# Layernorm statistics: the squares taken of the raw input, the variance corrected by the squared mean

## The chip, the cores and the metric

The kernel runs on one Trainium2 chip, as one program on all 8 of its cores. Each core has half of one of the four sequences. The metric is the device time of the slowest core in microseconds; it was 4414.04 us (median of 2 runs, 4406.3 and 4421.78) before the change.

## The reference

What is computed is a macaron layer: half a feed-forward layer, an attention layer, and half a feed-forward layer again, each on a layernorm of the running `x` (4 sequences, 4096 tokens, 1024 channels, float32).

```python
def _layernorm(x, axis=-1, eps=1e-5):
    m = jnp.mean(x, axis=axis, keepdims=True)
    v = jnp.var(x, axis=axis, keepdims=True)
    return (x - m) / jnp.sqrt(v + eps)

x = x + 0.5 * ffn(_layernorm(x), W_r, W_k, W_v, mu_r, mu_k)
x = x + attn(_layernorm(x), Wq, bq, Wk, bk, Wv, bv, Wo, bo)
x = x + 0.5 * ffn(_layernorm(x), W_r, W_k, W_v, mu_r, mu_k)
```

`ffn` mixes each token with the one before it (`xr`, `xk`), and gives `sigmoid(xr W_r) * (relu(xk W_k)^2 W_v)`. `attn` has 16 heads of 64 channels; a token sees its own chunk of 10 tokens and 25 tokens to the left.

## The kernel before

A core works through its 2048 tokens in four passes (q0 to q3) of 512 output tokens, with some tokens on either side: 560 columns in all, which are kept as two halves of 280 columns (h0, h1). Channels lie on the partitions, in 8 chunks of 128. `X` is the running activation in float32, `T` a float32 work tile, and every matmul operand is split into two bf16 tiles, high and low (`bfAh`/`bfAl`, `bfBh`/`bfBl`), so that a product takes three bf16 matmuls (L528: 24 matmuls, called a group below, for one 128x280 output over the 8 chunks).

Weights are split once at the start into a DRAM scratch by all of DVE, ACT and the queues, and later loaded 4 MB at a time into one of two slots (`wsl`, L364, on POOL's queue).

A pass has three layernorms (first FFN, attention, second FFN), each done by half: 6 half-layernorms in a pass, 24 in the program. One half-layernorm is `emit_ln_half` (L394 on). Its steps, in the order in which they are issued:

- L406: 8 float32 matmuls against a column of 1/1024 give the mean as one row in `misc`; L410 (DVE) copies it to the row `m32`; L412 (PE) spreads it over 128 partitions into `bca`; L414 (DVE) copies that to `mb_sb`.
- L417 (DVE) subtracts it: `T = X - mean`, all 8 chunks in one instruction ("tsub").
- For each of the 8 chunks: L425 (ACT) squares the chunk of `T` into a float32 buffer (`dtmp` and `xtmp` in turn), L428 (ACT) casts that to `bfBh`, L430 (DVE) writes the remainder to `bfBl`. Dependences are tracked by a half's whole tile, so a cast of L428 waits for the L430 of the chunk before it.
- L439: 16 matmuls sum both parts over the channels to the variance, one row in `misc`; L444 (DVE) copies it to `v32`; L446 and L449 (ACT) turn it into `exp(-0.5 ln(v + eps))`; L452 (PE) spreads it; L454 (DVE) copies that; L457 (DVE) multiplies `T` by it. Then come the token mixes (L485 to L518) or, for attention, the split into `bfAh`/`bfAl` (L466, L468).

Each engine has one in-order queue, and waits are semaphores. The order is written by `weave`: the steps of a half-layernorm are taken in turn, and before each of its four matmul steps (L406, L412, L439, L452) some background groups are issued, with their evictions. With 16 groups in the background two groups stand first, and two stand ahead of each matmul step; the rest follow. For the third layernorm's half 0 the background is the tail of attention (some 120 short steps, 21 ahead of each matmul step).

Of the kernel before, what the change touches and what calls it, by code (L numbers as in the profile page):

```python
# [9 lines left out]
ALU = mybir.AluOpType  # L10
# [130 lines left out]
def build_nc(stop_after=None):  # L141
# [20 lines left out]
    T = A("T", [128, NCH * P], F32)  # L162
# [21 lines left out]
    m32 = A("m32", [1, P], F32)  # L184
    v32 = A("v32", [1, P], F32)
# [43 lines left out]
    def st(eng, emit, r=(), w=(), dma=False, note=""):  # L229
        if _cap[0] is not None:  # L230
            _cap[0].append((eng, emit, r, w, dma, note))
            return None
        return pr.step(eng, emit, r=r, w=w, dma=dma, note=note)
# [69 lines left out]
    def init_v(v):  # L303
# [25 lines left out]
       r=["mu"], w=["mu"])  # L329
    st("vector", lambda v: v.tensor_tensor(out=bvl[:, :], in0=bvs[:, :], in1=bvh[:, :], op=ALU.subtract),  # L330
       r=["bv32", "bvh"], w=["bvl"])
# [41 lines left out]
    def chs(buf, ci, a, b):  # L373
        return buf[:, ci * P + a:ci * P + b]
# [17 lines left out]
    def sview(buf, a, b):  # L392
        return buf.ap().rearrange("p (c t) -> p c t", c=NCH)[:, :, a:b]

    def emit_ln_half(src, sres_base, hh, passlbl, want_hl=False):
        lbl = "%s.h%d" % (passlbl, hh)
        a, b = hh * HALF, (hh + 1) * HALF
        rT = "T%d" % hh
        rAh, rAl = "bfAh%d" % hh, "bfAl%d" % hh
        rBh, rBl = "bfBh%d" % hh, "bfBl%d" % hh  # L400
        rsrc = sres_base + "%d" % hh

        def mmm(t):
            ins = None
            for ci in range(NCH):
                ins = t.matmul(misc[0:1, 0:HALF], onemf[:, :], chs(src, ci, a, b),  # L406
                               start=(ci == 0), stop=(ci == NCH - 1))
            return ins
        st("tensor", mmm, r=[rsrc, "consts"], w=["misc"], note=lbl + " mean mm")
        st("vector", lambda v: v.tensor_copy(out=m32[:, a:b], in_=misc[0:1, 0:HALF]),  # L410
           r=["misc"], w=["m32" + str(hh)], note=lbl + " mean ev")
        st("tensor", lambda t: t.matmul(bca[:, 0:HALF], onecf[0:1, :], m32[:, a:b], start=True, stop=True),  # L412
           r=["m32" + str(hh), "consts"], w=["bca"], note=lbl + " mean bc")
        st("vector", lambda v: v.tensor_copy(out=mb_sb[:, a:b], in_=bca[:, 0:HALF]),  # L414
           r=["bca"], w=["mb" + str(hh)], note=lbl + " mb ev")

        st("vector", lambda v: v.tensor_tensor(  # L417
            out=sview(T, a, b), in0=sview(src, a, b),
            in1=mb_sb.ap()[:, a:b].unsqueeze(1).broadcast_to([128, NCH, b - a]), op=ALU.subtract),
           r=[rsrc, "mb" + str(hh)], w=[rT], note=lbl + " tsub")  # L420

        for ci in range(NCH):
            sqb = dtmp2[hh] if ci % 2 == 0 else xtmp2[hh]
            rsb = ("dtmp%d" % hh) if ci % 2 == 0 else ("xtmp%d" % hh)
            st("scalar", lambda s, _ci=ci, _b=sqb: s.activation(out=_b[:, :], in_=chs(T, _ci, a, b),  # L425
                                                                func=AF.Square),
               r=[rT], w=[rsb], note=lbl + " sq%d" % ci)
            st("scalar", lambda s, _ci=ci, _b=sqb: s.copy(out=chs(bfBh, _ci, a, b), in_=_b[:, :]),  # L428
               r=[rsb], w=[rBh], note=lbl + " sqh%d" % ci)
            st("vector", lambda v, _ci=ci, _b=sqb: v.tensor_tensor(out=chs(bfBl, _ci, a, b), in0=_b[:, :],  # L430
                                                                   in1=chs(bfBh, _ci, a, b), op=ALU.subtract),
               r=[rsb, rBh], w=[rBl], note=lbl + " sql%d" % ci)

        def mmv(t):
            first = True
            ins = None
            for ci in range(NCH):
                for bb in (bfBh, bfBl):
                    ins = t.matmul(misc[32:33, 0:HALF], onem[:, :], chs(bb, ci, a, b),  # L439
                                   start=first, stop=(ci == NCH - 1 and bb is bfBl))  # L440
                    first = False
            return ins
        st("tensor", mmv, r=[rBh, rBl, "consts"], w=["misc"], note=lbl + " var mm")
        st("vector", lambda v: v.tensor_copy(out=v32[:, a:b], in_=misc[32:33, 0:HALF]),  # L444
           r=["misc"], w=["v32" + str(hh)], note=lbl + " var ev")
        st("scalar", lambda s: s.activation(out=v32[:, a:b], in_=v32[:, a:b], func=AF.Ln,  # L446
                                            bias=epsap[0:1, :], scale=1.0),
           r=["v32" + str(hh), "consts"], w=["v32" + str(hh)], note=lbl + " lnv")
        st("scalar", lambda s: s.activation(out=v32[:, a:b], in_=v32[:, a:b], func=AF.Exp,  # L449
                                            bias=0.0, scale=nhalf[0:1, :]),  # L450
           r=["v32" + str(hh), "consts"], w=["v32" + str(hh)], note=lbl + " expv")
        st("tensor", lambda t: t.matmul(bca[:, 0:HALF], onecf[0:1, :], v32[:, a:b], start=True, stop=True),  # L452
           r=["v32" + str(hh), "consts"], w=["bca"], note=lbl + " r bc")
        st("vector", lambda v: v.tensor_copy(out=mb_sb[:, a:b], in_=bca[:, 0:HALF]),  # L454
           r=["bca"], w=["mb" + str(hh)], note=lbl + " rb ev")

        st("vector", lambda v: v.tensor_tensor(  # L457
            out=sview(T, a, b), in0=sview(T, a, b),
            in1=mb_sb.ap()[:, a:b].unsqueeze(1).broadcast_to([128, NCH, b - a]), op=ALU.mult),
           r=["mb" + str(hh)], w=[rT], note=lbl + " ln mul")  # L460
        if hh == 0 and not want_hl:
            st("vector", lambda v: v.tensor_copy(out=lncol.ap().unsqueeze(2),
                                                 in_=sview(T, HALF - 1, HALF)),
               r=[rT], w=["lncol"], note=lbl + " lncol")
        if want_hl:
            st("scalar", lambda s: s.copy(out=sview(bfAh, a, b), in_=sview(T, a, b)),  # L466
               r=[rT], w=[rAh], note=lbl + " ln hi")
            st("vector", lambda v: v.tensor_tensor(out=sview(bfAl, a, b), in0=sview(T, a, b),  # L468
                                                   in1=sview(bfAh, a, b), op=ALU.subtract),
               r=[rT, rAh], w=[rAl], note=lbl + " ln lo")  # L470
# [345 lines left out]
    def lnmix(hh, phase, want_hl=False):  # L816
        emit_ln_half(X, "X", hh, phase + " ln", want_hl=want_hl)
        if not want_hl:
            emit_mixes_half(hh, phase)

    if stop_after is not None:
        for g in phaseW_groups:
            replay(g)
        for q in range(NPASS):
            lbl = "q%d" % q
# [35 lines left out]
    else:  # L861
        prev_kv = None
        for q in range(NPASS):
            lbl = "q%d" % q
# [125 lines left out]
```

How the kernel before makes its waits and increments, by code:

```python
        def body(eng_obj, ename):  # L95
# [12 lines left out]
                if s.dma:  # L108
                    lane, use = s.seq
                    if use > 1:
                        sem = dsems[ename][lane]
                        k = id(sem)
                        if need.get(k, (None, -1))[1] < 16 * (use - 1):
                            need[k] = (sem, 16 * (use - 1))
                for k in sorted(need, key=lambda q: -need[q][1]):
                    sem, val = need[k]
                    if wm.get(k, 0) < val:
                        eng_obj.wait_ge(sem, val)
                        wm[k] = val
                last = s.emit(eng_obj)
                if s.dma:
                    lane, use = s.seq
                    last.then_inc(dsems[ename][lane], 16)
                else:
                    last.then_inc(sems[ename], 1)
            if ename == "sync" and dcnt["sync"]:
                for lane in range(self.NLANE):
                    n_uses = (dcnt["sync"] - lane + self.NLANE - 1) // self.NLANE
                    if n_uses:
                        eng_obj.wait_ge(dsems["sync"][lane], 16 * n_uses)
```

## Time and profile before

| | us |
|---|---|
| median of 2 runs | 4414.04 (4406.3 to 4421.78) |
| the profiled execution, whole | 4419.3 |
| its span, slowest core (core 0) | 4417.4 |
| spans of the other cores | 4392.0 to 4408.7 |
| PE busy (matmuls) | 3431.6, 78% of the span |
| DVE busy | 1474.8, 33% |
| ACT busy | 1065.5, 24% |
| mean granted TensorE clock, core 0 | 0.754 |

### The profile page before, as it was taken

The numbers are of one execution on the slowest core, as the hardware profiler recorded it, in microseconds if no ns is written. First come the engines' busy times: TensorE is split into PE (matmuls) and PEld (weight loads), VectorE is DVE, ScalarE is ACT, GpSimd is POOL, SyncE is SP. The second block draws the span as 40 slices with busy tenths as digits, with TensorE's granted clock in tenths as the row PEclk, the third lists the DMA queues.
The fourth block names the chain that finished last, engine by engine and source line by source line (L and its number), as shares of the span: only waits on it lengthen the run. The fifth ranks groups of instructions, "written<-read, shape, count | busy, mean of one in ns | idle before, by whom it ended". The sixth has DMA issues, their size and how long they took to land.

```text
span 4417.4 us, 71172 instructions; the slowest of 8 cores (4392.0 to 4417.4 us)
## 1 busy us (share of the span) xinstructions
PE 3431.6 (78%) x27248; PEld 2319.6 (53%) x27248; DVE 1474.8 (33%) x2937; ACT 1065.5 (24%) x2297; POOL 286.3 (6%) x412
## 2 busy tenths in 40 slices
PE   0037899996677899997676789998777798999677
PEld 0025555655555654665464555564554565565456
DVE  3422323334232223334413232333433232333431
ACT  2322212223223222222322222222222222222331
POOL 2311000001111000000201000000111100000010
PEclk6568986656888896656798898566787799665679
DMA  7650101001121211000112010100203010100021
GB/s 232 207 193 39 77 39 40 2 2 66 50 80 45 105 44 40 2 2 1 77 58 99 39 77 39 41 2 1 77 39 118 39 77 39 40 2 2 1 77 58
DMA packets 48767, 250.65 MB, mean 57 GB/s; under 512 B 12593, under 2 KB 28977, under 8 KB 43314
## 3 DMA queue, kind: packets, MB, share of 16 engines
q0 software_dynamic: 14720, 197.14, 11.3%
q1 hardware_dynamic: 33714, 48.96, 4.0%
q8 instruction: 223, 3.65, 0.3%
q14 instruction: 110, 0.90, 0.1%
HBM read 208.33 MB, written 37.75 MB: 56 GB/s over the span
## 4 chain that ended last, share of the span: by engine, by line
PE 66%; DVE 12%; DMA 10%; ACT 6%; issue 5%; POOL 1%; DVEq 0%; ACTq 0%; SPq 0%; POOLq 0%
PE gp L528 22%; PE sb L528 12%; PE sb L671 6%; PE pv L766 6%; PE misc L734 4%; PE sb L668 3%; PE sb L605 2%; PE gp L605 2%; PE misc L406 2%; DMA wsl<-sc_wfv 2%; PE misc L439 2%; DVE bfBl L430 2%; DMA y<-X 2%; ACT bfBh L428 2%; PE bca L751 2%
## 5 line engine op out<-in xcount | busy, mean ns | idle before, releaser
L528 PE MATMUL gp<-bfAh,wsl 128*128 128x280 bf16 (+2 forms) x4096 | 689.9, 277 | 216.5 <-DMA wsl<-sc_wfr 127.8
L528 PEld LDWEIGHTS gp<-bfAh,wsl 128*128 128x128 bf16 x4096 | 383.9, 101 | 310.7 <-issue 234.2
L528 PE MATMUL sb<-bfAh,wsl 128*128 128x280 bf16 x2560 | 481.6, 290 | 81.5 <-DMA wsl<-sc_wfv 53.1
L528 PE MATMUL gp<-bfAl,wsl 128*128 128x280 bf16 (+2 forms) x2048 | 543.8, 277 | 0.0
L528 PE MATMUL sb<-bfAl,wsl 128*128 128x280 bf16 x1280 | 371.3, 290 | 0.0
L528 PEld LDWEIGHTS sb<-bfAh,wsl 128*128 128x128 bf16 x2560 | 254.3, 100 | 153.5 <-issue 92.4
L668 PE MATMUL sb<-msb,idt 128*128 128x128 bf16 x832 | 229.6, 276 | 95.5 <-DVE qbl L640 63.7
L691 DVE TENSOR_TENSOR el<-e,eh 128x384 bf16<-128x384 f32 (+1 forms) x160 | 80.8, 505 | 588.9 <-ACT eh L688 588.9
L528 PE MATMUL gp<-aeh,wsl 128*128 128x128 bf16 (+1 forms) x2560 | 233.1, 231 | 16.0 <-DVE ael L787 11.0
L528 PE MATMUL sb<-bfBh,wsl 128*128 128x280 bf16 x1024 | 197.3, 295 | 59.2 <-ACT katmp L554 59.2
L528 PE MATMUL gp<-bfBh,wsl 128*128 128x280 bf16 x1024 | 197.5, 295 | 56.5 <-ACT katmp L554 56.5
L766 PE MATMUL pv<-eh,vth 128*64 128x128 bf16 (+2 forms) x832 | 238.4, 288 | 0.0
L734 PE MATMUL misc<-eh,ones 128*1 128x128 bf16 (+2 forms) x832 | 192.6, 258 | 57.6 <-DVE rb L755 27.9
L766 PE MATMUL pv<-eh,vtl 128*64 128x128 bf16 (+2 forms) x832 | 232.6, 281 | 0.0
L766 PE MATMUL pv<-el,vth 128*64 128x128 bf16 (+2 forms) x832 | 232.5, 281 | 0.0
L671 PE MATMUL sb<-qbh,bfBl 64*128 64x128 bf16 (+2 forms) x832 | 229.5, 276 | 0.0
L671 PE MATMUL sb<-qbl,bfBh 64*128 64x128 bf16 (+2 forms) x832 | 229.2, 275 | 0.0
L528 PE MATMUL gp<-ael,wsl 128*128 128x128 bf16 (+1 forms) x1280 | 228.8, 230 | 0.0
L528 PEld LDWEIGHTS gp<-bfAl,wsl 128*128 128x128 bf16 x2048 | 206.0, 102 | 39.5
L439 PE MATMUL misc<-bfBh,onem 128*1 128x280 bf16 x192 | 75.5, 401 | 194.4 <-DVE bfBl L430 78.1
L671 PE MATMUL sb<-qbh,bfBh 64*128 64x128 bf16 (+2 forms) x832 | 214.8, 258 | 0.0
L528 PEld LDWEIGHTS gp<-aeh,wsl 128*128 128x128 bf16 x2560 | 204.3, 108 | 15.7 <-issue 14.7
(176 smaller groups left out, 6016.1 us busy)
## 6 DMA issues: line engine op xcount, KB each, us to landing
wsl<-sc_wfr POOLq DMA_DIRECT2D x8, 4096.0 KB, 15.2
wsl<-sc_wfk POOLq DMA_DIRECT2D x8, 4096.0 KB, 16.5
wsl<-sc_wfv POOLq DMA_DIRECT2D x8, 4096.0 KB, 12.5
wsl<-sc_wak POOLq DMA_DIRECT2D x4, 4096.0 KB, 13.1
wsl<-sc_wav POOLq DMA_DIRECT2D x4, 4096.0 KB, 13.4
wsl<-sc_wq POOLq DMA_DIRECT2D x4, 4096.0 KB, 13.0
wsl<-sc_wo POOLq DMA_DIRECT2D x4, 4096.0 KB, 12.7
X<-x SPq DMA_DIRECT2D x8, 1120.0 KB, 5.9
```

Of the source, the lines that this page charges most:

```text
L406: ins = t.matmul(misc[0:1, 0:HALF], onemf[:, :], chs(src, ci, a, b), start=(ci == 0), stop=(ci == NCH - 1))
L428: st("scalar", lambda s, _ci=ci, _b=sqb: s.copy(out=chs(bfBh, _ci, a, b), in_=_b[:, :]), r=[rsb], w=[rBh], note=lbl + " sqh%d" % ci)
L430: st("vector", lambda v, _ci=ci, _b=sqb: v.tensor_tensor(out=chs(bfBl, _ci, a, b), in0=_b[:, :], in1=chs(bfBh, _ci, a, b), op=ALU.subtract ...
L439: ins = t.matmul(misc[32:33, 0:HALF], onem[:, :], chs(bb, ci, a, b), start=first, stop=(ci == NCH - 1 and bb is bfBl))
L528: ins = t.matmul(out_ap, wap(slot, reg, ci, d0, dn), rhs, start=first, stop=(ci == NCH - 1 and j == 2))
L605: t.matmul(_bank[0:_tsz, 0:512], bb[:, ci * P + _t0:ci * P + _t0 + _tsz], wap(_slot, reg, ci, _dh * 512, 512), start=first, stop=False)
L668: t.matmul(sb[_par][0:128, p * 128:(p + 1) * 128], idt[:, :], mbuf[:, p * 128:(p + 1) * 128], start=(p == 0), stop=False)
L671: t.matmul(sb[_par][0:tp, p * 128:p * 128 + sz], kb[p0:p0 + 64, _pr * P + ws + off:_pr * P + ws + off + tp], qb[p0:p0 + 64, _pr * 256 + qo ...
L691: v.tensor_tensor(out=elb[:, 0:npc], in0=e32b[:, 0:npc], in1=ehb[:, 0:npc], op=ALU.subtract)
L734: ins = t.matmul(misc[r0p:r0p + 1, 384:384 + _sz], ones[0:tp, 0:1], ee[0:tp, _par * 384 + p * 128:_par * 384 + p * 128 + _sz], start=first ...
L751: t.matmul(bca[0:64, 0:_sz], onecf[0:1, 0:64], _rsb[:, 0:_sz], start=True, stop=True)
L766: ins = t.matmul(pv[_bk][64 * par:64 * par + 64, 0:_sz], vb[0:tp, ti * E + 64 * hq:ti * E + 64 * hq + 64], ee[0:tp, par * 384 + p * 128:pa ...
```

## The change

The squares are taken of the input (`src`, which is `X`) in place of the centred `T`; their mean over the channels is then E[x²], and two DVE instructions on the row of 280 numbers turn it into the variance: the mean is squared in place (`msq`), and subtracted (`vcorr`). They stand between the copy of the row out of PSUM (L444) and the logarithm. The subtraction L417 stays as it is, since `T` is still needed for the normalized value.

```diff
-            st("scalar", lambda s, _ci=ci, _b=sqb: s.activation(out=_b[:, :], in_=chs(T, _ci, a, b),
+            st("scalar", lambda s, _ci=ci, _b=sqb: s.activation(out=_b[:, :], in_=chs(src, _ci, a, b),
                                                                 func=AF.Square),
-               r=[rT], w=[rsb], note=lbl + " sq%d" % ci)
+               r=[rsrc], w=[rsb], note=lbl + " sq%d" % ci)
...
         st("vector", lambda v: v.tensor_copy(out=v32[:, a:b], in_=misc[32:33, 0:HALF]),
            r=["misc"], w=["v32" + str(hh)], note=lbl + " var ev")
+        st("vector", lambda v: v.tensor_tensor(out=m32[:, a:b], in0=m32[:, a:b],
+                                               in1=m32[:, a:b], op=ALU.mult),
+           r=["m32" + str(hh)], w=["m32" + str(hh)], note=lbl + " msq")
+        st("vector", lambda v: v.tensor_tensor(out=v32[:, a:b], in0=v32[:, a:b],
+                                               in1=m32[:, a:b], op=ALU.subtract),
+           r=["v32" + str(hh), "m32" + str(hh)], w=["v32" + str(hh)], note=lbl + " vcorr")
```

No engine's order changes but for the two new instructions; what changes is what the squares wait for. ACT's queue where the squares of the second layernorm's half 0 (pass 0) begin, before:

```order
L559 CAST bfAh<-katmp 128x280 [waits sem_scalar]
L425 ACTIVATE dtmp<-T 128x280 [waits sem_vector]
L428 CAST bfBh<-dtmp 128x280 [waits sem_scalar]
L425 ACTIVATE xtmp<-T 128x280
L428 CAST bfBh<-xtmp 128x280 [waits sem_scalar,sem_vector]
```

The same place after the change (lines behind the insertion are 6 higher):

```order
L565 CAST bfAh<-katmp 128x280 [waits sem_scalar]
L425 ACTIVATE dtmp<-X 128x280
L428 CAST bfBh<-dtmp 128x280 [waits sem_scalar]
L425 ACTIVATE xtmp<-X 128x280
L428 CAST bfBh<-xtmp 128x280 [waits sem_scalar,sem_vector]
```

The first square no longer waits for DVE; the second cast (`bfBh<-xtmp`) still does, for the first remainder L430. DVE's queue behind the variance's matmuls, before (`katmp` and `X` are evictions of background groups):

```order
L561 TENSOR_TENSOR bfAl<-katmp,bfAh 128x280 [waits sem_scalar,sem_vector]
L444 COPY v<-misc 1x280 [waits sem_tensor]
L566 SCALAR_TENSOR_TENSOR katmp<-gp,T 128x280 [waits sem_vector,sem_tensor]
L570 TENSOR_TENSOR X<-X,katmp 128x280 [waits sem_vector]
L566 SCALAR_TENSOR_TENSOR katmp<-gp,T 128x280 [waits sem_vector,sem_tensor]
```

The same place after the change:

```order
L567 TENSOR_TENSOR bfAl<-katmp,bfAh 128x280 [waits sem_scalar,sem_vector]
L444 COPY v<-misc 1x280 [waits sem_tensor]
L446 TENSOR_TENSOR m<-m 1x280
L449 TENSOR_TENSOR v<-v,m 1x280 [waits sem_vector]
L572 SCALAR_TENSOR_TENSOR katmp<-gp,T 128x280 [waits sem_tensor]
L576 TENSOR_TENSOR X<-X,katmp 128x280 [waits sem_vector]
L572 SCALAR_TENSOR_TENSOR katmp<-gp,T 128x280 [waits sem_vector,sem_tensor]
```

Two instructions on one row stand between the copy of the variance and the next eviction; nothing else moved.

## Rows read from the trace of the kernel before

**Rows 1.** PE's waits: us in total, times, longest us, whole span, core 0.
```profile
PE gp L528 <- DMA wsl<-sc_wfr: 127.8, 2, 118.4
PE misc L439 <- DVE bfBl L430: 78.1, 5, 47.5
PE sb L668 <- DVE qbl L640: 63.7, 12, 13.0
...
PE misc L439 <- ACT katmp L557: 59.4, 7, 8.8
...
PE misc L439 <- ACT T L551: 57.0, 8, 7.7
...
PE bca L452 <- ACT v L449: 30.7, 1, 30.7
```

**Rows 2.** DVE timeline, second LN of pass 1: start us, us, work, [idle<-releaser].
```profile
1494.85 0.44 DVE L414 COPY mb_sb<-bca 128x280 f32<-128x280 f32 x1
1495.39 2.49 DVE L417 TENSOR_TENSOR T<-X,mb_sb 128x2240 f32<-128x2240 f32 x1
1499.03 0.45 DVE L430 TENSOR_TENSOR bfBl<-dtmp,bfBh 128x280 bf16<-128x280 f32 x1 [1.15 <-ACT bfBh L428]
...
1506.88 0.45 DVE L430 TENSOR_TENSOR bfBl<-xtmp,bfBh 128x280 bf16<-128x280 f32 x1 [0.67 <-ACT bfBh L428]
...
1511.69 0.44 DVE L444 COPY v<-misc 1x280 f32<-1x280 f32 x1 [0.81 <-PE misc L439]
```

**Rows 3.** ACT timeline, same half-LN; the last row is pass 2's.
```profile
1493.95 0.42 ACT L559 CAST bfAh<-katmp 128x280 bf16<-128x280 f32 x1
1497.98 0.44 ACT L425 ACTIVATE dtmp<-T 128x280 f32<-128x280 f32 x1 [3.60 <-DVE T L417]
1498.50 0.42 ACT L428 CAST bfBh<-dtmp 128x280 bf16<-128x280 f32 x1
...
1514.13 0.53 ACT L449 ACTIVATE v<-v,nhalf 1x280 f32<-1x280 f32 x1
...
2317.97 0.53 ACT L449 ACTIVATE v<-v,nhalf 1x280 f32<-1x280 f32 x1
```

**Rows 4.** PE timeline, same half-LN; the last two are pass 2's and 3's.
```profile
1507.69 0.39 PE L439 MATMUL misc<-bfBh,onem 128*1 128x280 bf16 x1 [8.37 <-ACT katmp L557]
...
1511.52 0.65 PE L528 MATMUL sb<-bfAh,wsl 128*128 128x280 bf16 x2
...
1517.77 0.73 PE L452 MATMUL bca<-v,onecf 1*128 1x280 f32 x2
...
2320.89 0.73 PE L452 MATMUL bca<-v,onecf 1*128 1x280 f32 x2
...
3442.90 0.39 PE L439 MATMUL misc<-bfBh,onem 128*1 128x280 bf16 x1 [6.08 <-ACT T L551]
```

**Rows 5.** Timeline of DVE, PE and ACT, third LN's half 0, pass 1.
```profile
2047.91 0.45 DVE L430 TENSOR_TENSOR bfBl<-xtmp,bfBh 128x280 bf16<-128x280 f32 x1 [0.95 <-ACT bfBh L428]
...
2048.90 0.27 PE L668 MATMUL sb<-msb,idt 128*128 128x128 bf16 x1 [12.71 <-DVE qbl L640]
...
2074.73 0.44 DVE L444 COPY v<-misc 1x280 f32<-1x280 f32 x1 [1.10 <-PE misc L439]
...
2075.88 0.53 ACT L449 ACTIVATE v<-v,nhalf 1x280 f32<-1x280 f32 x1
2076.32 0.55 ACT L680 ACTIVATE e<-sb,nb,sc 128x256 f32<-128x256 f32 x1
...
2080.28 0.20 PE L734 MATMUL misc<-eh,ones 128*1 128x48 bf16 x1 [0.51 <-DVE rb L755]
```

**Rows 6.** Windows: us, busy us (instructions) by engine, granted clock, DMA, GB/s.
```profile
1507.60:1511.50 3.90, 3.81 (x16) 1.88 (x16) 0.90 (x2) 1.70 (x5) 0.00 (x0) 0.50 0.95 405
...
3442.80:3446.80 4.00, 3.90 (x17) 1.95 (x18) 0.00 (x0) 0.04 (x1) 0.00 (x0) 0.50 0.00 0
```

**Rows 7.** Groups of instructions by line: busy us, mean ns of one | idle before.
```profile
L490 DVE TENSOR_TENSOR xtmp<-T,lncol 128x1 f32<-128x1 f32 x32 | 20.5, 639 | 0.0
```

## The prediction, made before the changed kernel ran

> **What bounds the kernel now.** I read the waits of PE first, because PE is busy for 78% of the span and almost everything else hangs on it: which of its idle times do the changed lines end? The variance matmuls L439 have three entries [rows 1]: 78.1, 59.4 and 57.0 us in 20 waits. The longest, 47.5 us, belongs to the first half-layernorm of the program, where the weights are still being split. Without it the sum is 78.1 - 47.5 + 59.4 + 57.0 = 147.0 us in 19 waits, 7.7 us each. The other five of the 24 are that first one and the four in which a tail of attention is the background (third layernorm, half 0).
>
> The names behind the arrows differ, so I looked at one of these waits in the timelines, on three engines [rows 2 to 4]. DVE copies the spread mean at 1494.85, runs the subtraction L417 from 1495.39 to 1497.88, and then stands idle for 1.15 us until the first remainder L430 at 1499.03. In between ACT, which had been idle for 3.60 us since 1494.37, squares at 1497.98 and casts at 1498.50. From then on there is one remainder in 1.12 us (1499.03 to 1506.88 are seven steps), since each cast waits for the remainder before it. The last ends at 1507.33, and PE starts 0.36 us later. So the name "ACT katmp L557" in that row of PE is not the cause: that instruction is a background eviction that ran meanwhile, and the last remainder of DVE ended the wait, as it did in the five that are named so. PE had run out of its two background groups 8.37 us earlier.
>
> Next I read how the variance travels to L452. L444 starts at 1511.69, and the exponential L449 ends at 1514.13 + 0.53 = 1514.66. PE takes L452 at 1517.77 without an idle time, because it had two background groups to run since 1511.52. This path therefore has 3.11 us to spare here; the least of the 19 is the one of pass 2, with 2318.50 to 2320.89, 2.4 us. The waits agree: L452 waited once in the program, 30.7 us, in the first half-layernorm [rows 1].
>
> **The squares.** In the new kernel the first square needs only `X`, and ACT is free at 1494.37. Square and cast (0.44 and 0.42 us) are done by about 1495.4, while DVE is still at L417. But the first remainder stands behind L417 on DVE's queue, so it cannot start before 1497.88. It starts there instead of at 1499.03. What is gained is the bubble of 1.15 us, less a few hundredths for the hand-over: I take 1.1 us. It is not the 2.49 us of L417, and it is not the whole 3.60 us that ACT idled. The seven steps of 1.12 us after it stay, as casts and remainders wait for each other as before. PE is idle at that time in all 19 cases, so each gives back 1.1 us: 19 x 1.1 = 20.9 us. Bounds: 1.0 (a hand-over of 0.15 us) and 1.25 (the remainder overlapping the end of L417), so 19.0 to 23.8 us.
>
> **The two added instructions.** The trace has no float32 product of two rows of 1x280. The nearest is the copy L444 on the same row, 0.44 us [rows 2]; the copy L414 on 128 partitions takes 0.44 us too, so one partition gets no discount. `msq` need not wait for anything and follows L444 directly (0.45 us); `vcorr` waits for `msq`, and such a pair has 0.54 us from start to start (L414 to L417). The logarithm is therefore late by 0.45 + 0.54 = 1.0 us; bounds 0.9 (two bare durations) and 1.4 (0.64 each, the slow 128x1 instruction of the trace, and the 0.1 between them [rows 7]). The Trainium skill says the same of the engine ("VectorE: DVE Perf Modes", section "The DRAIN you can't avoid"): a DVE instruction holds up the next until its pipe is empty, and what counts is how many there are, not the waits between them. By that rule alone, read without the timeline, 24 x 2 instructions would eat all that the squares give. The rows show where they stand, and that decides.
>
> In the 19 cases the 1.0 us lies beside PE's two background groups, whose cover is 2.4 us at the least: cost nothing. DVE has no work there (its next eviction comes after 1515). If that cover were gone, each would cost up to 1.0 us, 19 us in all.
>
> In the four with attention behind them it is otherwise [rows 5]. Their squares also stop PE: 12.71 us, until the remainder at 2047.91 lets DVE go on to the attention's `qbl` and PE to L668 (four such waits, most of the 63.7 us in rows 1). So 1.1 us is gained in each, 4.4 us. But behind L444 at 2074.73 the two activations end at 2076.41, ACT's next work is attention's exponential L680 at 2076.32, and PE is waiting for what follows from it at 2080.28. There the 1.0 us goes straight through: 4.0 lost. Net -0.4 us; bounds -4.4 (the delay doesn't show) and +1.2 (1.4 us lost in each).
>
> The first half-layernorm gains and loses nothing: PE waits 118.4 us afterwards for the first weights, which come when the splitting is done [rows 1].
>
> **Sum.** 20.9 + 0.4 = 21.3 us less than the profiled execution's 4419.3 us: 4398.0 us. That execution lies 5.3 us above the median of the runs, 4414.04; against the median the forecast is 4414.0 - 21.3 = 4392.7, rounded 4393 us, or -0.5%. A change of under about 2% either way can hardly be told from none in this kernel's measurement, so this counts as "same".
>
> **Rivals.**
>
> *Nothing is gained (4414 us).* Either the first remainder does not start earlier, since ACT has some other wait ahead of its first square, or the row's path has lost its cover and 1.0 us comes back in each of the 23. Against the first: ACT's row shows nothing between 1494.37 and 1497.98, and the square no longer has a wait. Against the second: the cover of 2.4 us. By this the sum is 0 to -23 x 0.1 = -2 us. Chance 0.14.
>
> *PE keeps its clock (4357 us).* After 8.37 us of idle PE runs the variance matmuls at 0.50 of its clock, 1.2 GHz, 0.24 us apart ((1511.52 - 1507.69) / 16). At 1.00 they would take half, so 1.9 us could be had in each of 19 if the shorter gap no longer cost the clock: 36 us more, 4393 - 36 = 4357. Against it: a gap of 6.08 us was followed by the same 0.50 [rows 4, 6], and the new gaps will mostly be 6.1 to 7.6 us; only that one would become 5.0. The Trainium skill ("TensorE: Matmul & The Clock Gate", section "HAM oscillation — how this bites in real kernels") also has idle gaps drop the clock; by it too these would not be spared. Chance 0.06.
>
> *Slower (4424 us).* The row's path outgrows its cover because small DVE instructions can be slow: one on 128x1 numbers takes 639 ns here, more than the 450 ns of one on 128x280 [rows 2, 7]. With d for each of the two new ones the logarithm is late by about 2d + 0.1. Against a cover of 3.1 us the 19 lose 19 x (2d - 3.0), the four lose 4 x (2d + 0.1), and 23 x 1.1 = 25.3 us are gained; the balance turns at d = 1.78 us. At d = 2 it is 19 + 16 - 25 = 10 us slower. Against it: no row of this size is over 0.64 us, and at d = 0.64 the 1.4 us still lie under the least cover. Chance 0.05.
>
> **How the numbers follow.** Forecast 0.75; nothing gained 0.14; the clock kept 0.06; slower 0.05. The forecast's own bounds, 19.0 - 1.2 to 23.8 + 4.4, give 4386 to 4396; the runs of one kernel spread by 8 us to either side of their median, which makes 4378 to 4404. To leave out no more than 2 in 10 the range reaches to the case of nothing gained and stops short of the clock's: 4374 to 4414. All cases lie between -1.3% and +0.2%, far from 2%; for something that none of them names I keep 0.02 on the fast side and 0.02 on the slow one, and 0.96 for within 2%.
>
> **What would show it.** In the changed profile: the first L425 of a half-layernorm starts before L417 ends, and the idle of 1.15 us ahead of the first L430 is gone. The waits of PE at L439 fall from 7.7 to about 6.6 us each (19 waits, 126 us). L452 still has a wait only in the first half-layernorm. The two new rows take 0.45 us each, 24 times, 21.6 us of DVE. The gap ahead of the attention's L734 grows by about 1 us in four places. I am wrong if L439's waits stay at 7.7 us, if L452 begins to wait, or if the time moves by more than the 21 us and the runs' spread.

## The result, and the profile after

The changed kernel takes 4387.04 us (median; 4381.89 the lowest), against 4422.07 (4406.3) for the kernel before, run beside it. The ratio is 0.9939, with an interval of 0.9918 to 0.9959: some 27 us of the 4414 are gone, -0.6%. Forecast were 4393 us and -0.5%. Runs in which a die of the chip was slowed down are left out of the ratios but not of the medians. The profiled execution took 4384.07 us, with a span of 4382.5 on its slowest core, core 0.

PE's waits in the changed kernel; us in total, times, longest. The lines behind the insertion are 6 higher than before, so L458 is the old L452, L534 the old L528, L674 the old L668.

```profile
PE gp L534 <- DMA wsl<-sc_wfr: 128.2, 2, 117.4
PE misc L439 <- DVE bfBl L430: 70.5, 5, 45.3
...
PE sb L674 <- DVE qbl L646: 58.1, 12, 11.5
...
PE misc L439 <- ACT katmp L563: 50.8, 7, 7.6
PE misc L439 <- ACT T L557: 47.8, 8, 6.3
...
PE bca L458 <- ACT v L455: 31.1, 1, 31.1
...
PE gp L534 <- DVE bfAl L567: 2.5, 1, 2.5
```

Against [rows 1] the entries of L439 fell from 78.1, 59.4 and 57.0 to 70.5, 50.8 and 47.8. Without the first half-layernorm (45.3) that is 123.8 us in 19 waits, 6.5 each, where it was 147.0 and 7.7: 23.2 us less. L458 still waits just once, in the first half-layernorm. The attention's wait for `qbl` is down from 63.7 to 58.1.

DVE in the place of [rows 2], the second layernorm's half 0 of pass 1; start, duration, work, and in brackets the idle time ahead of it:

```profile
1490.27 2.49 DVE L417 TENSOR_TENSOR T<-X,mb_sb 128x2240 f32<-128x2240 f32 x1
1492.68 0.44 DVE L430 TENSOR_TENSOR bfBl<-dtmp,bfBh 128x280 bf16<-128x280 f32 x1
1493.79 0.45 DVE L430 TENSOR_TENSOR bfBl<-xtmp,bfBh 128x280 bf16<-128x280 f32 x1 [0.67 <-ACT bfBh L428]
...
1504.82 0.44 DVE L444 COPY v<-misc 1x280 f32<-1x280 f32 x1 [0.31 <-PE misc L439]
1505.19 0.43 DVE L446 TENSOR_TENSOR m<-m 1x280 f32<-1x280 f32 x1
1505.72 0.44 DVE L449 TENSOR_TENSOR v<-v,m 1x280 f32<-1x280 f32 x1
```

The 1.15 us of idle time ahead of the first L430 are gone. It even starts at 1492.68, which is 2.41 us after L417 started and 0.08 before the profile ends L417 (1490.27 + 2.49). Before it was 3.64 us after (1495.39 to 1499.03). So 1.23 us are gained here. All 24 half-layernorms show the same 2.41 now, and the 19 had 3.63 to 3.69 before. The second remainder still follows 1.11 us later. The last three rows are the longer way of the variance: from L444 over `msq` to `vcorr` 0.37 + 0.53 = 0.90 us.

ACT at the same place shows why no more than that could be had:

```profile
1489.16 0.43 ACT L425 ACTIVATE dtmp<-X 128x280 f32<-128x280 f32 x1
1489.68 0.42 ACT L428 CAST bfBh<-dtmp 128x280 bf16<-128x280 f32 x1
1490.01 0.43 ACT L425 ACTIVATE xtmp<-X 128x280 f32<-128x280 f32 x1
1493.26 0.42 ACT L428 CAST bfBh<-xtmp 128x280 bf16<-128x280 f32 x1 [2.82 <-DVE bfBl L430]
```

The first square and cast are done by 1490.10, before L417 has even begun on DVE. Then ACT's second cast stands for 2.82 us, until the first remainder has come out of DVE's queue behind L417. This is what is left of the idle time of 3.60 us of [rows 3], now three instructions further on.

PE, the first and the last matmuls of L439 there:

```profile
1501.33 0.39 PE L439 MATMUL misc<-bfBh,onem 128*1 128x280 bf16 x1 [7.12 <-ACT katmp L563]
1501.52 0.44 PE L439 MATMUL misc<-bfBl,onem 128*1 128x280 bf16 x1
...
1504.31 0.28 PE L439 MATMUL misc<-bfBh,onem 128*1 128x280 bf16 x1
1504.43 0.28 PE L439 MATMUL misc<-bfBl,onem 128*1 128x280 bf16 x1
```

The gap is 7.12 us in place of 8.37 [rows 4], and the matmuls again start some 0.23 us apart, the spacing of the clock's 1.2 GHz level [rows 6]; 0.12 comes only among the last. The time from the first to the last of the 16, added up over the 24 half-layernorms, is 73.7 us on core 0 (74.8 before). The eight cores had 74.1 to 75.4 before and have 73.7 to 76.1 now, so the clock gave nothing back here that can be told from that spread.

The added rows, by line; busy us, mean ns of one:

```profile
L449 DVE TENSOR_TENSOR v<-v,m 1x280 f32<-1x280 f32 x24 | 10.5, 438 | 2.9 <-DVE m L446 0.5
...
L446 DVE TENSOR_TENSOR m<-m 1x280 f32<-1x280 f32 x24 | 10.3, 428 | 0.0
```

They take 0.43 and 0.44 us each, 20.8 us of DVE's time, near the forecast (0.45 and 21.6).

### The profile page after: what moved, and what is told of

Read it like the earlier page. It is cut to its first block, busy times and chain, and to the rows that moved or that the text cites. A ratio compares the mean times of both kernels' runs of the same rounds, so it can differ in the third digit from the quotient of the medians.

```text
span 4382.5 us, 71222 instructions; the slowest of 8 cores (4361.1 to 4382.5 us)
## 1 busy us (share of the span) xinstructions
PE 3413.5 (78%) x27248; PEld 2313.3 (53%) x27248; DVE 1490.6 (34%) x2985; ACT 1062.1 (24%) x2297; POOL 287.4 (7%) x412
## 4 chain that ended last, share of the span: by engine, by line
PE 66%; DVE 11%; DMA 10%; issue 6%; ACT 6%; POOL 1%; DVEq 0%; ACTq 0%; SPq 0%; POOLq 0%
PE gp L534 21%; PE sb L534 12%; PE sb L677 7%; PE pv L772 6%; PE misc L740 4%; PE sb L674 3%; DMA wsl<-sc_wfv 2%; PE sb L611 2%; PE gp L611 2%; PE misc L406 2%; DVE bfBl L430 2%; PE misc L439 2%; DMA y<-X 2%; PE bca L757 2%; ACT bfBh L428 2%
## 5 line engine op out<-in xcount | busy, mean ns | idle before, releaser
L534 PE MATMUL gp<-bfAh,wsl 128*128 128x280 bf16 (+2 forms) x4096 | 686.6, 277 | 221.5 <-DMA wsl<-sc_wfr 128.2
L534 PEld LDWEIGHTS gp<-bfAh,wsl 128*128 128x128 bf16 x4096 | 382.9, 101 | 314.4 <-issue 238.9
L534 PE MATMUL sb<-bfAh,wsl 128*128 128x280 bf16 x2560 | 478.1, 289 | 84.3 <-DMA wsl<-sc_wfv 53.0
L534 PE MATMUL gp<-bfAl,wsl 128*128 128x280 bf16 (+2 forms) x2048 | 542.3, 276 | 0.0
L534 PE MATMUL sb<-bfAl,wsl 128*128 128x280 bf16 x1280 | 369.4, 289 | 0.0
L534 PEld LDWEIGHTS sb<-bfAh,wsl 128*128 128x128 bf16 x2560 | 253.2, 100 | 153.7 <-issue 93.9
L674 PE MATMUL sb<-msb,idt 128*128 128x128 bf16 x832 | 230.3, 277 | 91.2 <-DVE qbl L646 58.1
L534 PE MATMUL gp<-aeh,wsl 128*128 128x128 bf16 (+1 forms) x2560 | 234.4, 231 | 13.9 <-DVE ael L793 11.4
L534 PE MATMUL gp<-bfBh,wsl 128*128 128x280 bf16 x1024 | 192.6, 291 | 60.1 <-ACT katmp L560 60.1
L534 PE MATMUL sb<-bfBh,wsl 128*128 128x280 bf16 x1024 | 192.5, 291 | 60.1 <-ACT katmp L560 60.1
L534 PE MATMUL gp<-ael,wsl 128*128 128x128 bf16 (+1 forms) x1280 | 230.1, 231 | 0.0
L534 PEld LDWEIGHTS gp<-bfAl,wsl 128*128 128x128 bf16 x2048 | 205.1, 101 | 38.7
L534 PEld LDWEIGHTS gp<-aeh,wsl 128*128 128x128 bf16 x2560 | 204.9, 108 | 16.0 <-issue 14.9
L740 PE MATMUL misc<-el,ones 128*1 128x128 bf16 (+2 forms) x832 | 212.4, 285 | 0.0
```

The lines of the kernel that those rows point to most:

```text
L534: ins = t.matmul(out_ap, wap(slot, reg, ci, d0, dn), rhs, start=first, stop=(ci == NCH - 1 and j == 2))
L674: t.matmul(sb[_par][0:128, p * 128:(p + 1) * 128], idt[:, :], mbuf[:, p * 128:(p + 1) * 128], start=(p == 0), stop=False)
L740: ins = t.matmul(misc[r0p:r0p + 1, 384:384 + _sz], ones[0:tp, 0:1], ee[0:tp, _par * 384 + p * 128:_par * 384 + p * 128 + _sz], start=first ...
```

## The experiments

**Each half of the change alone.** The theory: the squares give all of the gain, and the two rows cost next to nothing since they lie beside PE's background groups. The rival: the rows cost about 1 us in each of the 23 half-layernorms, and the squares give so much more. The first kernel keeps the two rows and takes the squares of `T` again:

```diff
-            st("scalar", lambda s, _ci=ci, _b=sqb: s.activation(out=_b[:, :], in_=chs(src, _ci, a, b),
+            st("scalar", lambda s, _ci=ci, _b=sqb: s.activation(out=_b[:, :], in_=chs(T, _ci, a, b),
                                                                 func=AF.Square),
-               r=[rsrc], w=[rsb], note=lbl + " sq%d" % ci)
+               r=[rT], w=[rsb], note=lbl + " sq%d" % ci)
```

> Squares of T as before, with the two added row instructions (so the squared mean is taken off a variance that is already centred: the normalization is slightly off). Theory (the rows lie beside PE's two background groups in 19 half-layernorms, and are on the path only in the four with attention behind them): 4 x 0.9 = 4 us slower than before, about 4418 us, ratio 1.001; L439 waits 147 us as before. Rival (the rows are on the path everywhere): 23 x 0.9 = 21 us slower, 4435 us, ratio 1.005.

Measured: 0.9975 to 1.0042, middle 1.0008 (4420.07 us), +3.5 us. PE's waits at L439 in it:

```profile
PE misc L439 <- DVE bfBl L430: 77.1, 5, 46.9
...
PE misc L439 <- ACT katmp L563: 59.7, 7, 9.1
...
PE misc L439 <- ACT T L557: 58.1, 8, 7.6
```

Without the first they are 77.1 - 46.9 + 59.7 + 58.1 = 148.0 us, as before the change. The second kernel has the squares of `X` and not the two rows:

```diff
-        st("vector", lambda v: v.tensor_tensor(out=m32[:, a:b], in0=m32[:, a:b],
-                                               in1=m32[:, a:b], op=ALU.mult),
-           r=["m32" + str(hh)], w=["m32" + str(hh)], note=lbl + " msq")
-        st("vector", lambda v: v.tensor_tensor(out=v32[:, a:b], in0=v32[:, a:b],
-                                               in1=m32[:, a:b], op=ALU.subtract),
-           r=["v32" + str(hh), "m32" + str(hh)], w=["v32" + str(hh)], note=lbl + " vcorr")
```

> Squares of X, without the two row instructions (the mean square is used as the variance). Theory: all of the bubble is gained, 23 x 1.23 = 28 us, and nothing is given back in the four attention cases: about 4386 us, ratio 0.9937, some 4 us under the changed kernel. Rival (the rows cost 0.9 us in each of 23 and the squares gave more than the bubble): 27 + 21 = 48 us faster, 4366 us, ratio 0.989.

Measured: 0.9931 [0.9891, 0.9971] (4384.62 us), -30 us. The two effects, +3.5 and -30, add up to the change's -27. The squares carry the gain. The rows' own cost is small against the noise: the first kernel's interval reaches from 11 us faster to 19 us slower, which holds the theory's 4 us and leaves out the rival's 21, if narrowly. The second interval's edge all but touches the rival's 0.989.

**What holds the first remainder.** If it stands behind L417 on DVE's queue, as the forecast had it, moving L417 behind the eight remainders frees the rest of ACT's idle time:

```diff
-        st("vector", lambda v: v.tensor_tensor(
-            out=sview(T, a, b), in0=sview(src, a, b),
-            in1=mb_sb.ap()[:, a:b].unsqueeze(1).broadcast_to([128, NCH, b - a]), op=ALU.subtract),
-           r=[rsrc, "mb" + str(hh)], w=[rT], note=lbl + " tsub")
         for ci in range(NCH):
...
+        st("vector", lambda v: v.tensor_tensor(
+            out=sview(T, a, b), in0=sview(src, a, b),
+            in1=mb_sb.ap()[:, a:b].unsqueeze(1).broadcast_to([128, NCH, b - a]), op=ALU.subtract),
+           r=[rsrc, "mb" + str(hh)], w=[rT], note=lbl + " tsub")
```

> The changed kernel with the subtraction L417 moved behind the eight remainders on DVE. Theory (after the change the first remainder is held by L417 on DVE's queue alone): it starts 2.3 us earlier in the 19, 44 us under the changed kernel, about 4343 us, ratio 0.984; L439 waits fall from 124 to about 80 us; nothing more in the four attention cases, where the subtraction then stands ahead of the evictions that PE waits for. Rival (the casts and remainders are held by something else, ACT or the mean): no gain, 4387 us; or the late subtraction delays the copy of the variance and its cover goes, 4387 us with waits at L452.

This run gave no ratio (its lowest time was 4387.62 us), and it was made again:

> The kernel of e3_sub_late again, for its time: on the undisturbed die its cores took 4320 to 4339 us. Theory: 44 us under the changed kernel, about 4343 us, ratio 0.984. Rival: no gain, 0.994.

Measured: 0.9864 [0.9848, 0.988], 33 us under the change, where 44 were expected. Five of PE's waits in it, on core 0 (L425 are the remainders in this kernel):

```profile
PE misc L439 <- DVE bfBl L425: 57.2, 5, 42.0
...
PE misc L439 <- ACT katmp L563: 33.7, 7, 5.0
...
PE misc L439 <- ACT T L557: 29.1, 8, 3.7
...
PE gp L534 <- DVE bfAl L567: 6.1, 4, 2.5
PE sb L534 <- DVE bfAl L567: 4.2, 4, 1.1
```

L439's waits are 57.2 - 42.0 + 33.7 + 29.1 = 78.0 us, so 46 us went from the place that was meant. The last two entries are waits of the background groups for DVE's L567; together they were 2.5 us in the change, and are 10.3 here. Evictions of the background now stand behind the late subtraction: 8 of the 13 us that are missing. The other 5 were not traced; they are less than the two ratios can tell, whose intervals together leave about 11 us to either side of the 33.

**Without the gap.** If PE waits only because eight steps of 1.12 us begin so late, they can all run ahead of the mean, since the squares of `X` need neither mean nor `T`. The loop over the chunks is issued first in the half-layernorm, in all but the third layernorm's half 0, where it comes just ahead of the subtraction:

```diff
+        def squares():
+            for ci in range(NCH):
...
+        if sq_first:
+            squares()
...
+        if not sq_first:
+            squares()
```

> The changed kernel with the squares, casts and remainders issued ahead of the mean's matmuls in all but the four attention cases, so that they run beside background groups. Theory (PE's wait at L439 is the chain of casts and remainders, which now needs only X): the 124 us of waits at L439 go, and PE keeps its clock there (the 16 matmuls take 1.9 in place of 3.4 us, 19 x 1.5 = 28 us): about 4387 - 124 - 28 = 4235 us, ratio 0.96. Rival (the evictions of the background groups are now held behind the squares on ACT and DVE, and PE waits for its four banks instead): between 4320 and 4387 us, with waits of L534 on ACT in the place of those of L439.

No ratio came of it (4253.82 and 4244.44 us in two of its runs); again:

> The kernel of e4_squares_first again, for an interval: two of its runs took 4244 and 4254 us. Theory: 4249 us, ratio 0.963. Rival (a run by chance): above 0.975.

Measured: 0.9620 [0.9605, 0.9636], lowest 4239.3 us. Its list of PE's waits has no entry for the variance matmuls (L444 in this kernel). Three entries that it has, on core 0:

```profile
PE bca L427 <- DVE m L425: 75.1, 4, 64.6
...
PE gp L539 <- DVE bfAl L572: 4.6, 4, 2.5
...
PE sb L539 <- DVE bfAl L572: 2.7, 4, 1.1
```

DVE and PE in the second layernorm's half 0 of pass 1, core 0 (L412 are the remainders, L434 the subtraction):

```profile
1409.89 0.45 DVE L412 TENSOR_TENSOR bfBl<-dtmp,bfBh 128x280 bf16<-128x280 f32 x1 [0.40 <-ACT bfBh L410]
...
1417.74 0.45 DVE L412 TENSOR_TENSOR bfBl<-xtmp,bfBh 128x280 bf16<-128x280 f32 x1 [0.67 <-ACT bfBh L410]
...
1426.95 2.49 DVE L434 TENSOR_TENSOR T<-X,mb_sb 128x2240 f32<-128x2240 f32 x1
...
1429.23 0.28 PE L444 MATMUL misc<-bfBh,onem 128*1 128x280 bf16 x1
1429.35 0.28 PE L444 MATMUL misc<-bfBl,onem 128*1 128x280 bf16 x1
...
1432.36 0.40 PE L539 MATMUL sb<-bfAh,wsl 128*128 128x280 bf16 x2 [1.06 <-DVE bfAl L572]
```

The eight remainders are done 9 us before the subtraction, while PE works on the background, and the variance matmuls follow a group without a gap, 0.12 us apart. In the row of that stretch the granted clock is the number 1.00 (behind it the DMA's share and GB/s):

```profile
1429.20:1431.20 2.00, 2.00 (x17) 1.26 (x16) 0.60 (x2) 1.02 (x3) 0.55 (x1) 1.00 0.32 82
```

The first-to-last times of the 24 sum to 44.5 us on core 0, from 73.7. So 123.8 us of waits and 29 of clock went, 153 in all. Three short waits for the mean at L427 (75.1 - 64.6 = 10.5 us; the long one belongs to the first half-layernorm, as before) and the evictions behind the subtraction (the 1.06 us above is one; 7.3 us in all, 2.5 in the change) came back. That leaves about 138, and 141 were measured. This is the best version, 3.8% (3.6 to 4.0) below the kernel before.

**How much cover the two rows have.** The forecast took PE's 2.4 us at L452 as the least cover. I lengthened the path by dependent row instructions (0.54 us each, the row's maximum with itself) behind `vcorr`, four and eight of them in each half-layernorm:

```diff
+        for _k in range(4):
+            st("vector", lambda v: v.tensor_tensor(out=v32[:, a:b], in0=v32[:, a:b],
+                                                   in1=v32[:, a:b], op=ALU.max),
+               r=["v32" + str(hh)], w=["v32" + str(hh)], note=lbl + " pad")
```

> The changed kernel with four more dependent instructions on the row of 280 behind the correction (each the maximum of the row with itself, so the values stay), some 0.54 us each, 2.2 us in all. After the change the least cover at L452 is 1.4 us, most are 1.8 to 2.0 us, and the four in attention's K and V stage have about 9 us. Theory (the row's path is free as long as PE's two background groups last, and on the path beyond): 15 x 0.3 + 4 x 2.2 = 13 us over the changed kernel, about 4400 us, ratio to before 0.997. Rival (each such instruction is paid in full in 23): 50 us, 4437 us, 1.005. Rival (the row is free everywhere): 4387 us, 0.994.

> The same with eight, 4.3 us in all. Theory: 15 x 2.4 + 4 x 4.3 = 53 us over the changed kernel, about 4440 us, ratio 1.006, with some 36 us of new waits at L452 (L462 and L463 here); so the second four cost about 40 us where the first four cost 13. Rival (paid in full): 99 us, 4486 us, 1.016. Rival (free): 4387 us.

Measured: 0.9996 [0.9984, 1.0007] with four, 25 us over the change, and 1.0091 [1.0072, 1.011] with eight, 67 us over it. Four cost twice what I had expected. PE's waits at the spreading matmul (L462 here) don't show that; four, then eight:

```profile
PE bca L462 <- ACT v L459: 36.6, 8, 33.3
```

```profile
PE bca L462 <- ACT v L459: 66.4, 15, 35.9
```

Without the first half-layernorm 3.3 us and 30.5 us. So the cover ended on another engine. In the half 1 of the first and third layernorms the copy L454 (L460 after the change), which takes the spread row out of PSUM, stands on DVE's queue behind two background evictions, and ACT takes those only after the exponential. ACT and DVE there, third layernorm, pass 1, before the change (L449 is the exponential, L554 the first step of an eviction):

```profile
2172.36 0.53 ACT L449 ACTIVATE v<-v,nhalf 1x280 f32<-1x280 f32 x1
2173.57 0.40 ACT L554 ACTIVATE katmp<-gp 128x280 f32<-128x280 f32 x1 [0.69 <-PE gp L528]
...
2178.46 0.45 DVE L454 COPY mb_sb<-bca 128x280 f32<-128x280 f32 x1
```

And after it:

```profile
2166.74 0.53 ACT L455 ACTIVATE v<-v,nhalf 1x280 f32<-1x280 f32 x1
2167.18 0.38 ACT L560 ACTIVATE katmp<-gp 128x280 f32<-128x280 f32 x1
...
2169.48 0.40 ACT L560 ACTIVATE katmp<-gp 128x280 f32<-128x280 f32 x1 [0.82 <-DVE bfAl L567]
...
2171.02 0.45 DVE L567 TENSOR_TENSOR bfAl<-katmp,bfAh 128x280 bf16<-128x280 f32 x1 [1.75 <-ACT bfAh L565]
2171.50 0.45 DVE L460 COPY mb_sb<-bca 128x280 f32<-128x280 f32 x1
```

And with eight pads:

```profile
2196.07 0.53 ACT L459 ACTIVATE v<-v,nhalf 1x280 f32<-1x280 f32 x1
2196.51 0.38 ACT L564 ACTIVATE katmp<-gp 128x280 f32<-128x280 f32 x1
...
2200.83 0.45 DVE L464 COPY mb_sb<-bca 128x280 f32<-128x280 f32 x1
```

From the end of the exponential to the copy there were 2178.46 - 2172.89 = 5.57 us before, and ACT had 0.69 us of idle time ahead of the eviction. After the change it is 2171.50 - 2167.27 = 4.23, with the eviction right behind the exponential, and with eight pads 2200.83 - 2196.60 = 4.23 again. That is the floor: ACT and DVE work through two evictions, whatever PE does. Here the path had 1.3 us to spare before. In the eight half-layernorms of this kind the stretch from the exponential to the copy was 4.88 to 6.45 us before, so 0.65 to 2.2 were to spare, and it is 4.23 to 4.53 after the change: nothing is left, and any further delay is paid in full. To see whether it is these, the four pads went into them alone (`range(4 if hh == 1 and not want_hl else 0)`), and in another kernel into half 0 of the first and second layernorms alone:

> Four more row instructions (2.2 us) behind the correction as in e5_pad4, but only in the half 1 of the first and third layernorm (8 half-layernorms: those whose background is the FFN's k groups). Theory after e5 and e6 (in these 8 the end of the row's path is not L452 on PE but the copy of the spread row on DVE, which stands behind two background evictions that ACT takes up only after the exponential; in the changed kernel it comes 4.30 us after the exponential's end in all of them, with nothing to spare): all of it shows, 8 x 2.2 = 17 us over the changed kernel, ratio to before 0.998. Rival (the cover is PE's two groups, as I predicted, 1.8 to 2.0 us here): 8 x 0.3 = 2 us, ratio 0.994.

> The same four, but only in the half 0 of the first and second layernorm (8 half-layernorms, of which the program's first waits for DMA anyway). Theory (here the row's path ends at L452 on PE, with 1.4 to 2.4 us to spare): 7 x 0.3 = 2 us over the changed kernel, ratio 0.994 to 0.995. Rival (every such instruction is on the path here too): 7 x 2.2 = 15 us, ratio 0.997.

Measured: 0.9965 [0.9942, 0.9988], 11 us over the change, in the first; 0.9931 [0.9877, 0.9986] in the second (lowest 4386.7 us), no cost that shows. The first is nearer to the theory's 17 us than to the rival's 2, but its interval reaches almost down to the rival; the second one's interval holds both numbers. The lowest times say the same less noisily: 4395.7 and 4386.7 us, where the change's lowest is 4381.9. The two kernels' own traces decide it. From the subtraction's start to that copy the eight take 1.7 to 2.6 us longer in the first, 17.9 us together; in the second no half-layernorm with pads takes over 0.4 us longer, the program's first aside. In the kernel with four pads everywhere, counted in the same way, they cost 2.2 us in each of the eight, 2.0 in each of the four with attention behind them and 0.3 in seven others: 28 us, where 25 were measured. Eight pads come to about 70 so, measured 67.

## Why the prediction was right

**The bubble of DVE: right, a little small.** I took 1.1 us for each of 19 and bounds of 1.0 and 1.25. It was 1.23 (1.22 to 1.28 over the 19), at the upper bound, where the remainder overlaps the end of L417. By that the term is 19 x 1.23 = 23.4 us; the waits of L439 show 23.2. This is the term that was mis-sized, by some 2.5 us. With it the sum is 23.4 + 0.4 = 23.8, and the measured 27 has an interval of 18 to 36 us.

**Not the whole idle time of ACT: right.** That the gain would be neither 2.49 nor 3.60 us follows from DVE's queue. The late subtraction shows it: with L417 out of the way another 46 us went from L439's waits.

**The name in PE's row: right.** "ACT katmp" and "ACT T" stood beside L439's waits in 15 of 20. These entries shrank with the remainders' chain and vanished when it ran ahead of the mean, though ACT's evictions were still there.

**The two rows beside PE's groups: right in the price, wrong in the cover.** The step that failed is "cover is 2.4 us at the least: cost nothing". Eight of the 19 had 0.65 to 2.2 us, on DVE's copy behind two evictions, not on PE; the forecast's "DVE has no work there" holds only where no such evictions stand ahead of the copy. In three of them (0.65 us to spare) the 0.90 us no longer fitted, and the copy comes 0.25 us later after L444 than before; in the others it did. That the rows cost next to nothing in the 19 is therefore in part luck. At the upper bound that I gave (1.4 us) five of the eight would have paid, and the slower rival's turning point of 1.78 us for each instruction was too high by the same mistake: four pads, 2.2 us, cost 25.

**The four with attention behind: right.** The rows of PE, DVE and ACT there, third layernorm's half 0 of pass 1:

```profile
2042.41 0.27 PE L674 MATMUL sb<-msb,idt 128*128 128x128 bf16 x1 [11.19 <-DVE qbl L646]
...
2068.97 0.44 DVE L444 COPY v<-misc 1x280 f32<-1x280 f32 x1 [1.10 <-PE misc L439]
...
2071.03 0.53 ACT L455 ACTIVATE v<-v,nhalf 1x280 f32<-1x280 f32 x1
2071.46 0.54 ACT L686 ACTIVATE e<-sb,nb,sc 128x256 f32<-128x256 f32 x1
...
2075.42 0.20 PE L740 MATMUL misc<-eh,ones 128*1 128x48 bf16 x1 [1.17 <-DVE rb L761]
```

PE's wait fell from 12.71 [rows 5] to 11.19 us, a gain of 1.5 (the four of this kind together from 50.6 to 45.4, 1.3 each). From L444 to PE's matmul behind the exponential it is now 2075.42 - 2068.97 = 6.45 us (5.55 before), a loss of 0.90. The gap ahead of that matmul grew from 0.51 to 1.17. I had a net gain of 0.1 in each. These rows would allow 0.6, and the four on average 0.4, by which the sum would grow by 1.2 us.

**The rivals.** "Nothing is gained" fell with the bubble. "PE keeps its clock" fell too: 73.7 us against 74.8, gaps of 5.9 to 7.6 us and the lower level behind them. It came true in full when there was no gap at all, and now and then in the late subtraction: behind its gaps of 3.6 to 5.1 us two of core 0's 19 stretches took 1.78 us (after gaps of 3.61 and 3.68), while the others took 2.3 to 3.5. "Slower" needed 1.78 us for each instruction, and they take 0.44.

**The count of DVE instructions.** Every one of the 48 has its 0.43 us in the trace, 20.8 us in all, and measured alone they cost 3.5, at most 19 by the interval. By the rule that the forecast weighed against the timeline (the Trainium skill, "VectorE: DVE Perf Modes", section "The DRAIN you can't avoid": their number is what counts) it would have been all of it. What decided was what lay beside them.

## What to carry to other kernels

Taking a wait away moves an instruction only as far as the next thing that holds it, which here was the queue of another engine: the first square starts 3.7 us earlier against L417, and its remainder 1.23. When a step is added under cover, follow its result to the last instruction that needs it, on every engine, and look what is queued ahead of that one; then test the cover with two sizes of padding, since a cover that is almost used up looks the same as a large one. Where a value no longer depends on the step before it, moving its whole chain ahead can be worth several times the edit that made it independent (here 3.8% against 0.6%), because here the gap and the low clock behind it went together.

## What the runs showed that I had not expected

A DVE instruction that waits for nothing begins before the one ahead of it has ended by the profile: `msq` 0.37 us after L444's start (duration 0.44), the first remainder 0.08 us before the end of L417. The pair with a dependence needs 0.53 us from start to start, for a duration of 0.43. The Trainium skill has this distinction ("VectorE: DVE Perf Modes", section "Two Vector instructions with no wait between them"): one that is held, by where its operands begin on the partitions, starts only when all earlier ones have finished, and others may start sooner. The two rows named first agree with it; the overlap is only 0.07 to 0.08 us.

A shorter gap did not give PE's clock back. In both kernels the 16 matmuls ran at the lower level for most of their length behind every one of the 19 gaps, of 6.1 to 8.8 us before and 5.9 to 7.6 after. With no gap ahead of them the same 19 took 1.78 us from the first to the last in place of 3.1 to 3.5, at 1.00 where the stretch was looked at, just as the four with attention behind them did in every kernel. Between the two, behind the 3.6 to 5.1 us of the late subtraction, it went either way, on one core and at nearly the same gap: the sum of the 24 was 66.5 to 72.2 us over the cores.
